# Attention and feed-forward block: the engines' orders of stages are rewritten

### What does this kernel compute?

```python
xn, ln = layernorm(ctx) * g + b, layernorm(layernorm(x)) * g + b
q = ln @ Wq.T                                            # 4 heads of 64
k, v = concat([xn @ Wkv.T, ln @ Wlkv.T], axis=1) split   # 512 keys
qn, kn = rmsnorm(q) * 64**-0.5, rmsnorm(k)               # per head, with gammas
attn = softmax(where(mask, qn @ kn.T, -max))
x = x + (attn @ v) @ Wo.T + bo
z = layernorm(x)
light = gelu(rms_norm(z) @ light_w1 + b1) @ light_w2 + b2        # 256 -> 128 -> 256
# per sequence: scores of 256 tokens, 50 steps of coordinate descent, top 256 of 256
heavy = gelu(rms_norm(z) @ heavy_w1 + b1) @ heavy_w2 + b2        # 256 -> 1024 -> 256
x = x + light + heavy
```

### What does the change do?

On every engine the first three passes (`first_pass` to `third_pass`) and the last are written out as lists of their own, and `step(t)` runs for t = 1 to 14 (on GpSimd to 17). In the steady pass TensorE begins with the value projection of t + 1 and the last two score units of t, which ended the pass before; the query transposes come ahead of the latent ones, the second half of the keys is transposed before the first, and `project_qk(t + 2, 1)`, `scores(t + 1, 2)` and `scores(t + 1, 4)` move ahead. The other engines' stages are placed anew around that. `residual_stats` runs two batches behind instead of one, at the head of VectorE's pass, and `mv2` has two buffers. `ctx_transposes` and both halves of `k_transposes` wait for what they read themselves. Nothing is computed that wasn't before. The diff shows TensorE's lists whole; of VectorE and ScalarE it leaves out the first and second pass (and ScalarE's last one), and of GpSimd the first three.

```diff
-        mv2 = sb("mv2", [P, TT, 2])
+        mv2 = [sb(f"mv2_{p}", [P, TT, 2]) for p in range(2)]
...
             def ctx_transposes(f):
+                pe.wait_ge(ln_ready, f + 1)
                 if f:
...
             @of_batch
             def k_transposes(f, c):
+                pe.wait_ge(ctx_scaled, f + 1)
                 if c:
                     pe.wait_ge(rd["qT"], f + 1)
+                elif f + 1 < B:
+                    pe.wait_ge(rd["lnT"], f + 2)
                 else:
-                    pe.wait_ge(ctx_scaled, f + 1)
-                    if f + 1 < B:
-                        pe.wait_ge(rd["lnT"], f + 2)
-                    else:
-                        pe.wait_ge(rd["v01"], f + 1)
+                    pe.wait_ge(rd["v01"], f + 1)
...
+            def first_pass():
+                lat_transposes(0)
+                ctx_transposes(0)
+                pe.wait_ge(wlat_lo_s, 1)
+                project_qk(0, 0)
+                project_qk(0, 1)
+                pe.wait_ge(wctx_lo_s, 1)
+                project_ctx(0, 0)
+                project_ctx(0, 1)
+
+            def second_pass():
+                project_v(0)
+                lat_transposes(1)
+                ctx_transposes(1)
+                q_transposes(0)
+                k_transposes(0, 0)
+                k_transposes(0, 1)
+                project_qk(1, 0)
+                scores(0, 0)
+                project_qk(1, 1)
+                scores(0, 2)
+                project_ctx(1, 0)
+                project_ctx(1, 1)
+                scores(0, 4)
+
+            def third_pass():
+                project_v(1)
+                scores(0, 6)
+                lat_transposes(2)
+                prob_transposes(0, 0)
+                q_transposes(1)
+                prob_transposes(0, 1)
+                ctx_transposes(2)
+                k_transposes(1, 0)
+                prob_transposes(0, 2)
+                k_transposes(1, 1)
+                project_qk(2, 0)
+                prob_transposes(0, 3)
+                scores(1, 0)
+                prob_transposes(0, 4)
+                project_qk(2, 1)
+                prob_transposes(0, 5)
+                prob_transposes(0, 6)
+                scores(1, 2)
+                prob_transposes(0, 7)
+                weighted_values(0, 0)
+                scores(1, 4)
+                weighted_values(0, 1)
+                project_ctx(2, 0)
+                project_ctx(2, 1)
+
             def step(t):
+                project_v(t + 1)
+                scores(t, 6)
+                q_transposes(t + 1)
                 lat_transposes(t + 2)
                 prob_transposes(t, 0)
-                q_transposes(t + 1)
-                if t == 1:
-                    pe.wait_ge(wo_lo_s, 1)
                 out_projection(t - 1, kind_bank["y"])
                 ctx_transposes(t + 2)
-                k_transposes(t + 1, 0)
                 k_transposes(t + 1, 1)
                 prob_transposes(t, 1)
                 prob_transposes(t, 2)
-                if t == B - 1:
-                    z_transposes(0, 0, first=True)
-                if t == -2:
-                    pe.wait_ge(wlat_lo_s, 1)
+                k_transposes(t + 1, 0)
+                prob_transposes(t, 3)
                 project_qk(t + 2, 0)
-                prob_transposes(t, 3)
-                if t == B - 1:
-                    z_transposes(0, 1, first=True)
                 scores(t + 1, 0)
                 prob_transposes(t, 4)
+                project_qk(t + 2, 1)
                 prob_transposes(t, 5)
-                if t == B - 1:
-                    pe.wait_ge(w_lo_s, 6)
-                    pe.wait_ge(s_masked, 8 * B + 2)
-                    hidden(0, 0)
-                project_qk(t + 2, 1)
+                scores(t + 1, 2)
+                prob_transposes(t, 6)
                 prob_transposes(t, 7)
-                prob_transposes(t, 6)
-                scores(t + 1, 2)
                 weighted_values(t, 0)
+                scores(t + 1, 4)
                 weighted_values(t, 1)
-                scores(t + 1, 4)
-                if t == -2:
-                    pe.wait_ge(wctx_lo_s, 1)
                 project_ctx(t + 2, 0)
                 project_ctx(t + 2, 1)
-                project_v(t + 2)
-                scores(t + 1, 6)
 
             pe.wait_ge(vecs_in, 16)
-            for t in range(-2, B):
+            first_pass()
+            second_pass()
+            third_pass()
+            pe.wait_ge(wo_lo_s, 1)
+            for t in range(1, B - 1):
                 step(t)
+            scores(B - 1, 6)
+            prob_transposes(B - 1, 0)
+            out_projection(B - 2, kind_bank["y"])
+            prob_transposes(B - 1, 1)
+            prob_transposes(B - 1, 2)
+            z_transposes(0, 0, first=True)
+            prob_transposes(B - 1, 3)
+            z_transposes(0, 1, first=True)
+            prob_transposes(B - 1, 4)
+            prob_transposes(B - 1, 5)
+            prob_transposes(B - 1, 6)
+            pe.wait_ge(w_lo_s, 6)
+            pe.wait_ge(s_masked, 8 * B + 2)
+            hidden(0, 0)
+            prob_transposes(B - 1, 7)
+            weighted_values(B - 1, 0)
+            weighted_values(B - 1, 1)
             hidden(0, 1)
...
                 dve.wait_ge(x2_read, t + 1)
-                if t:
-                    dve.wait_ge(zr_ready, t)
-                dve.bn_aggr(mv2[:, 0, :], st6b[:, 0, :])
-                dve.bn_aggr(mv2[:, 1, :], st6b[:, 1, :]).then_inc(mv2_ready, 1)
+                if t > 1:
+                    dve.wait_ge(zr_ready, t - 1)
+                dve.bn_aggr(mv2[t % 2][:, 0, :], st6b[:, 0, :])
+                dve.bn_aggr(mv2[t % 2][:, 1, :], st6b[:, 1, :]).then_inc(mv2_ready, 1)
                 dve.wait_ge(mv2_ready, t + 1)
-                dve.tensor_copy(mean2[:, TT * t:TT * (t + 1)], mv2[:, :, 0:1].rearrange("p j o -> p (j o)")
+                dve.tensor_copy(mean2[:, TT * t:TT * (t + 1)], mv2[t % 2][:, :, 0:1].rearrange("p j o -> p (j o)")
                                 ).then_inc(x2_stats, 1)
...
+            def third_pass():
+                moments(2)
+                kT_low(0, 0)
+                kT_low(0, 1)
+                mask_and_min(0, 0)
+                mask_and_min(0, 1)
+                ctx_high(1)
+                mask_and_min(0, 2)
+                square_sums_lat(1)
+                mask_bias(1)
+                mask_and_min(0, 3)
+                normalise(2)
+                inverse_sums(0, 0)
+                mask_and_min(0, 4)
+                mask_and_min(0, 5)
+                square_sums_ctx(1)
+                scale_lat(1)
+                mask_and_min(0, 6)
+                lat_high(2)
+                inverse_sums(0, 2)
+                probT_even(0, 0)
+                qT_low(1)
+                inverse_sums(0, 4)
+                mask_and_min(0, 7)
+
             def step(t):
+                residual_stats(t - 2)
+                kT_low(t, 0)
+                probT_even(t - 1, 2)
+                kT_low(t, 1)
+                inverse_sums(t - 1, 6)
+                mask_and_min(t, 0)
+                mask_and_min(t, 1)
                 probT_even(t - 1, 4)
-                ctx_high(t + 1)
-                if t == -1:
-                    dve.wait_ge(wctx_hi_s, 1)
-                    dve.tensor_sub(wctx_lo[:, :, :], wctx_raw, wctx_hi[:, :, :].bitcast(F32)).then_inc(wctx_lo_s, 1)
                 moments(t + 2)
-                probT_even(t - 1, 6)
                 mask_and_min(t, 2)
                 mask_and_min(t, 3)
+                probT_even(t - 1, 6)
+                ctx_high(t + 1)
                 square_sums_lat(t + 1)
+                mask_and_min(t, 4)
                 normalise(t + 2)
-                if t == -2:
-                    dve.wait_ge(wlat_hi_s, 1)
-                    dve.tensor_sub(wlat_lo[:, :, :], wlat_raw, wlat_hi[:, :, :].bitcast(F32)).then_inc(wlat_lo_s, 1)
-                mask_and_min(t, 4)
+                mask_bias(t + 1)
                 inverse_sums(t, 0)
+                inverse_sums(t, 2)
                 mask_and_min(t, 5)
                 oT_low(t - 1)
-                if t == -1:
-                    dve.wait_ge(wo_hi_s, 1)
-                    dve.tensor_sub(wo_lo[:, :, :], wo_raw, wo_hi[:, :, :].bitcast(F32)).then_inc(wo_lo_s, 1)
-                    dve.wait_ge(rows_in, 16)
-                    dve.tensor_reduce(rt_sum[:, :], row_b[:, 3, :], AX_X, ALU.add).then_inc(setup_v, 1)
-                if t == -1:
-                    mask_bias(0)
                 scale_lat(t + 1)
-                inverse_sums(t, 2)
                 square_sums_ctx(t + 1)
                 mask_and_min(t, 6)
                 mask_and_min(t, 7)
-                if t == B - 1:
-                    z_tiles(0)
+                inverse_sums(t, 4)
                 probT_even(t, 0)
-                lat_high(t + 2)
                 qT_low(t + 1)
                 residual(t - 1, kind_bank["y"])
```

(229 more changed lines are left out.)

### What does the profiler show before the change?

One profiled execution on the slowest core, in us unless ns is written; L12 is line 12 of the kernel. 1 busy time (PEld: TensorE's weight loads), 2 busy tenths in 40 slices (PEclk: granted clock), 3 DMA queues, 4 the chain that ended last, 5 costly groups with the idle time before them and its releaser, 6 DMA issues.

```text
span 623.4 us, 11279 instructions
## 1 busy us (share of the span) xinstructions
PE 573.9 (92%) x3828; PEld 467.2 (75%) x3828; DVE 488.7 (78%) x1301; ACT 379.8 (61%) x804; POOL 341.6 (55%) x373
## 2 busy tenths in 40 slices
PE   1778989899999999999999998799999999999997
PEld 1656767677677677778777776589898898999986
DVE  3664889899999899999999987768989757455454
ACT  3447687677677677767767765636544445544452
POOL 1657698898898889889888875430101101011000
PEclk9978999999999999999999999999999999999999
DMA  9501101101101101101100000000000021010010
GB/s 303 156 3 33 35 1 35 34 1 35 35 2 36 35 0 35 35 1 35 35 2 2 1 1 1 1 1 1 1 1 1 1 101 35 1 34 0 34 36 34
DMA packets 20032, 18.26 MB, mean 29 GB/s; under 512 B 5136, under 2 KB 18960, under 8 KB 19984
## 3 DMA queue, kind: packets, MB, share of 16 engines
q1 hardware_dynamic: 19696, 17.04, 8.6%
q10 hardware_dynamic: 288, 0.60, 0.3%
HBM read 13.45 MB, written 4.19 MB: 28 GB/s over the span
## 4 chain that ended last, share of the span: by engine, by line
PE 55%; POOL 19%; DVE 18%; ACT 3%; issue 3%; DMA 1%; SPq 0%; DVEq 0%; ACTq 0%; POOLq 0%
PE bank L440 16%; PE bank L424 16%; PE bank L264 10%; POOL rr L1156 8%; POOL prob L1169 6%; DVE prob L623 5%; PE bank L372 4%; PE bank L387 3%; DVE probT L630 2%; DVE ss L593 2%; POOL kc L1162 2%; PE bank L349 2%; DVE st L557 1%; POOL ss L1154 1%; PE bank L413 1%
## 5 line engine op out<-in xcount | busy, mean ns | idle before, releaser
L1169 POOL TENSOR_SCALAR prob<-prob,rden 128x512 f32<-128x512 f32 x128 | 107.5, 852 | 12.9 <-DVE rden L636 12.9
L992 ACT ACTIVATE prob<-prob,mn 128x512 f32<-128x512 f32 x128 | 93.1, 730 | 22.4 <-DVE mn L623 22.4
L1076 ACT ACTIVATE prob<-bank,vecs_sb 128x512 f32<-128x512 f32 x72 | 49.6, 689 | 89.6 <-PE bank L424 89.0
L623 DVE CUSTOM_DVE_ANT_0 prob<-bank,maskb 128x512 f32<-128x512 f32 x128 | 84.0, 684 | 22.8 <-PE bank L264 22.5
L1228 POOL TENSOR_TENSOR x_all<-x_all,row_b 128x1024 f32 x8 | 19.4, 2428 | 142.4 <-DVE qk L739 142.4
L755 DVE TENSOR_TENSOR h_lo<-prob,h_hi 128x512 fp32r<-128x512 f32 x72 | 56.7, 788 | 49.3 <-ACT h_hi L1081 48.2
L440 PE MATMUL bank<-w_hi,h_hi 128*128 128x256 f32 x288 | 82.9, 288 | 0.5 <-ACT h_hi L1081 0.5
L440 PE MATMUL bank<-w_hi,h_lo 128*128 128x256 f32 x288 | 81.5, 283 | 0.0
L440 PE MATMUL bank<-w_lo,h_hi 128*128 128x256 f32 x288 | 81.3, 282 | 0.0
L372 PE MATMUL bank<-vecs_sb,prob 128*128 128x128 f32 x512 | 71.7, 276 | 9.1 <-POOL prob L1169 5.6
L1156 POOL TENSOR_TENSOR rr<-ss,neg_half 128x16 f32<-128x16 f32 (+1 forms) x32 | 74.1, 2314 | 2.7
(11 more groups left out here) (156 smaller groups left out, 1487.4 us busy)
## 6 DMA issues: line engine op xcount, KB each, us to landing
x_all<-in_x SPq DMA_DIRECT2D x16, 256.0 KB, 2.8
out<-x_all SPq DMA_DIRECT2D x7, 512.0 KB, 3.0
c_in<-in_ctx_in SPq DMA_DIRECT2D x16, 192.0 KB, 2.9
x_all<-in_w SPq DMA_DIRECT2D x2, 1152.0 KB, 11.4
c_in<-in_ctx_in SPq DMA_DIRECT2D x16, 64.0 KB, 3.0
sq<-in_w_lat SPq DMA_DIRECT2D x1, 768.0 KB, 7.2
row_b<-in_rows ACTq DMA_DIRECT2D x1, 512.0 KB, 6.0
prob<-in_w_ctx SPq DMA_DIRECT2D x1, 512.0 KB, 8.0
```

What stands on the lines that cost most here:

```text
L623: dve.tensor_tensor_reduce(prob[:, u, :], s_bank[u % 2][:, :], maskb[t % 2][:, :], 1.0, BIG, ALU.add, ALU.min, mn[:, u:u + 1]).then_inc(s_ ...
L992: act.activation(prob[:, u, :], prob[:, u, :], ACT.Exp, bias=mn[:, u:u + 1], scale=-1.0, accum_out=den[:, u:u + 1]).then_inc(e_done, 1)
L1076: act.activation(h_raw[m % 3], bank[4 + m % 3][:, :], ACT.Gelu, bias=vh[:, 4 + m:5 + m]).then_inc(gelu_done, 1)
L1169: pool.tensor_scalar(prob[:, u, :], prob[:, u, :], rden[:, u:u + 1], 1.0, ALU.mult, ALU.mult).then_inc(p_ready, 1)
```

### What were the times without the change?

| | before |
|---|---|
| time, median of 3 runs | 625.81 us (625.16 to 626.24) |
| profiled execution | 625.26 us, its span 623.4 us |
| TensorE (PE) busy | 573.9 us, 92% |
| VectorE (DVE) busy | 488.7 us, 78% |
| ScalarE (ACT) busy | 379.8 us, 61% |
| GpSimd (POOL) busy | 341.6 us, 55% |
| chain that ended last, by engine | PE 55%, POOL 19%, DVE 18%, ACT 3% |

### What was predicted before the run?

TensorE was taken to set the pace without being full; about 5 us from steady waits, 2 to 3 from the fill and 1 to 2 from the last pass, together 8 to 10 of 625.8, gave 617 us, range 608 to 627.

### Faster or slower?

Change in run time: -1.5%.

The changed kernel takes 615.58 us (median, 615.06 to 616.93) against 625.48 us for the kernel before in the same comparison: a ratio of 0.9846, 95% interval 0.9824 to 0.9867, or 9.9 us less. Its span is 613.6 us.

A forecast was written before the change was run, and what follows sets the result against it.

The forecast's parts named there:

- Steady passes: 78 to 374 us: half of TensorE's 10.4 us of waits for scaled probabilities and context keys returns, about 5 us.
- score units that VectorE gets earlier: Steady passes: score pairs ahead of later transposes and between weighted-value products reach busy VectorE earlier; no size of its own.
- Fill: 15.6 to 62 us, TensorE busy 35.52 of 46.4 us: 2 to 3 us return; GpSimd powers in its chain stay.
- Last pass: 374 to 405 us, where TensorE is idle 6.15 us: 1 to 2 us return.
- The residual sums: VectorE: one pass later and with two buffers, they leave the wait for their projection; no size of its own.
- The way to the other side: Steady passes: later key work adds 0.4 us of wait before scores in each of 14, about 631 us; slower: chance 0.18.

### Why was the prediction right?

**The time.** 617 us was forecast, for a gain of 8 to 10 us; 615.58 us was measured, 9.9 us less. The direction, the size and the two main places, steady waits and fill, were right. The shares were not, and that they add up to the forecast is in part luck: the fill gave about twice its share, the steady passes somewhat less than theirs and the last pass nothing.

**Main cause.** Two placements carry the gain. In the fill, TensorE no longer stands still for masks: the context projection of batch 1 goes ahead of the third pair of score units, and VectorE does the moments of batch 2 ahead of the first masks. In passes 1 to 6 (from the latent transposes of batch 3 to those of batch 9), GpSimd writes the low parts of the feed-forward weights (the splitting, 2.67 us a piece for w1) behind the probability scalings that TensorE needs next, not ahead of the last three; 5.6 us of waits for scaled probabilities are gone. Undoing the splitting alone in the changed kernel gave 620.26 us, undoing the fill's placements alone 620.45 us, both 624.39 us, which is the time before (ratio 0.9998, 0.9983 to 1.0013).

The two are necessary, not sufficient: the splitting and the late score units put into the old kernel, without the other moves, gave 625.63 us. With the splitting alone moved there, the waits for scaled probabilities went, but TensorE waited 3.0 us for VectorE's copies of transposed probabilities (not at all before), 4.1 us for scaled keys (1.1 before) and 3.2 us for ScalarE's copies (1.4 before), and passes 1 to 6 took 142.1 us against 141.2. The first of these come from the splitting itself: at its late place in the old order it lay beside a cast or the mask bias on VectorE, and in each pass one of these was drawn out until the splitting had ended, in pass 2 from 0.41 to 2.28 us. In the changed kernel nothing that runs beside the splitting is drawn out. This is read from the times in the traces; no run moved the VectorE work alone, and which moves of the rewrite are needed besides the two placements wasn't settled. Moving ScalarE's copy of the context transposes ahead as well gave 626.8 us.

**Steady passes: half of 10.4 us of waits, 5 us.** Passes 1 to 6 gained 5.1 us, passes 7 to 12 gave back 1.1 us, which leaves 4.0. The size was nearly right, but the prediction spread it over 14 passes and did not name the splitting; all 5.6 us of waits for probabilities lay in the passes that contain one. What it named, score units that VectorE gets earlier, did not bring it alone: with all the new orders in place but the splitting undone, passes 1 to 6 took 141.4 us, as long as before. The Trainium skill, in "PSUM — Partial Sum Buffer", section "Engine vs sequencer instructions", says that the queues of ScalarE, VectorE and GpSimd are strictly first in, first out, and that matmuls start and complete in program order. The trace agrees: with the splitting undone, in pass 2, a scaling of 0.69 us starts at 106.55 us, where the 2.67 us of splitting from 103.89 on end, and TensorE, idle for 0.71 us, goes on at 107.29. The longer stop of that run, 1.83 us in pass 1, came by way of VectorE: TensorE waited for the low part of the keys, which stood behind a copy that took 2.22 us instead of 0.17 and ended with the splitting.

**Fill: 2 to 3 us.** This term was too small: from the latent transposes of batch 1 to those of batch 3 the kernel gained 6.3 us (5.7 and 0.6, the latter within the scatter), and undoing two of the fill's placements cost 4.9 us. The prediction named the granted clock of 0.83 there but counted only waits. This wait cost twice: before, 2.28 us of standing were followed by ten projection products in 4.64 us at about half clock, against 2.58 us after. The Trainium skill, in "TensorE: Matmul & The Clock Gate", section "What's actually happening", says that the clock has two states, 1.2 and 2.4 GHz, and that K, the share of the clock's pulses that is let through, is "binary". The rows agree: where a stretch stays on one level the granted clock is 0.50 (34 to 36 us, after) or 1.00 (40.3 to 46.2 us, after), and the mean of 0.52 over 42.7 to 49.4 us before is nearly all at the lower one.

**Last pass: 1 to 2 us.** Nothing came: 49.3 us from the latent transposes of batch 15 to the feed-forward part's first product, before and after.

**The residual sums "leave the wait for their projection".** This was a misreading of the diff. An order that repeats has no beginning: the sums stand at the head of the next pass with an index lower by one, which is nearly the same place. VectorE's timeline of a late pass, before:

```profile
288.05 0.68 DVE L664 TENSOR_TENSOR x_all<-bank,x_all 128x512 f32<-128x512 f32 x1
288.65 0.15 DVE L636 RECIPROCAL rden<-den 128x2 f32<-128x2 f32 x1
288.77 0.43 DVE L671 BATCH_NORM_STATS2 st6b<-x_all 128x6 f32<-128x256 f32 x1
```

and after:

```profile
276.99 0.69 DVE L722 TENSOR_TENSOR x_all<-bank,x_all 128x512 f32<-128x512 f32 x1
277.60 0.47 DVE L638 CAST lnT_hi<-lnT 128x512 fp32r<-128x512 f32 x1
277.99 0.42 DVE L729 BATCH_NORM_STATS2 st6b<-x_all 128x6 f32<-128x256 f32 x1
```

The residual is added, one short operation follows, then come the sums, in both; the low part of the keys follows them, at 291.71 and 280.78 us. The value projection and the last two score units, which ended the pass before and now begin it, are turned in the same way.

**The way to the other side.** The prediction feared longer waits in front of the scores, among other things because one more probability scaling runs ahead of the key scaling: 0.4 us a pass in 14 passes, and 631 us. TensorE's wait for scaled keys did grow, from 4.8 to 7.6 us between 78 and 374 us, but in passes 1 to 6, where the waits for probabilities had stood (1.1 to 3.9 us), and behind batch 15 (1.1 to 1.8 us). The passes without a splitting did get longer, from 22.27 to 22.46 us, yet not by this way: in passes 7 to 12 the wait for scaled keys went from 3.0 to 2.8 us and TensorE's idle time from 3.7 to 2.8 us, while its busy time for the same products grew from 129.9 to 132.0 us. Why the same products take longer in the new order is open.

### What carries over to other kernels?

When several in-order engines go round in passes, read a reordering as a circle first: stages moved from the end of one pass to the head of the next haven't moved, and what is left of the diff is short. Look for work without a near consumer (a weight splitting) that stands ahead of work that TensorE will wait for, and for short waits of TensorE after which its clock falls. Before it is moved, look at what the other engines do beside its new place: in the old order the splitting held up VectorE's casts there. Test such a placement by undoing it in the new kernel: put alone into the old one it may show nothing, since another wait takes its place.

### What did the runs show of the hardware?

Stops of TensorE of about 2 us were followed by a lowered clock, also well after the start: with the splitting undone, 1.83 us of standing up to 79.67 us were followed by a granted clock of 0.67 from 82 to 86 us. Not every stop was: 1.46 us up to 115.95 us, with the splitting late in the old kernel, were followed by 1.00 from 118 to 122 us.

A splitting on GpSimd drew out VectorE instructions beside it, but not all kinds. With the splitting late in the old kernel, casts of 128x512 numbers within SBUF took 0.90 to 2.28 us instead of 0.41, and each ended 0.27 to 0.29 us behind the splitting; with it put back in the changed kernel, a copy of 128x2 numbers took 2.22 us. Statistics (0.41 us), masked minima (0.66 to 0.69 us) and copies out of PSUM (0.68 us) beside the changed kernel's splittings kept their length.

In every kernel with the new fill, also with two of its places undone, GpSimd's first power of the 128x8 sums took 3.30 us, and in every one with the old fill 1.66 us; later ones mostly 1.67 us in both. The new fill has this cost in it, and no run explains it.
